# Row maxima of a cross-attention, brought together by a 16-column product of masked maxima and spread by a 4-column product

## The chip, the cores and the metric

The kernel runs as one launch on the 8 cores of one Trainium2 chip. The batch of 32 is split into 4 elements per core; every core runs the same program on its own elements, and no core talks to another. The metric is the device time in microseconds (us) of the slowest core. Engines are named as in the profile: PE (TensorE), PEld (its weight loads), DVE (VectorE), ACT (ScalarE), POOL (GpSimd), SP (SyncE, which only issues transfers here).

## What is computed

One block of three residual layers on x (32 x 64 tokens of 256 features): a cross-attention to a context of 1601 rows, a gated attention in the block itself, and a mixture of 8 experts. The change touches only the cross-attention:

```
q = einsum('bld,dhk->blhk', layernorm(x), wq) + bq          # 16 heads of 16
k = einsum('bld,dhk->blhk', ctx, wk) + bk ;  v = ... wv + bv # 1601 keys
logits = einsum('bqhd,bkhd->bhqk', q / sqrt(16), k) + bias
attn = softmax(logits, axis=-1)
x = x + einsum('bqhd,hdf->bqf', einsum('bhqk,bkhd->bqhd', attn, v), wo) + bo
...
x = x + gated_attention(layernorm(x)) ;  x = x + experts(layernorm(x))
```

All of it is float32. Before the exponential, each row of logits (one query of one head, 1601 keys) has its largest value subtracted; this document is about how that largest value is put together.

## The kernel before, in words

The cross-attention of a core is 32 rounds (NROUND), R = 0 to 31: 4 batch elements x 2 halves of the heads make 8 chunks n, and each chunk has 4 rounds g = 0 to 3. A round scores 32 queries against all keys for four pairs r of heads. The keys of a row lie in four quarters a: PSUM partition 32 a + q holds query q and the keys of quarter a, 416 of them (padded), and each r has a PSUM bank of its own. So one row's maximum lies in four partitions that are 32 apart.

What a round R does, engine by engine. Each engine runs its list in order, and semaphores tie the lists together; there is no scheduler beside the order of the code:

- PE: `turn_tops(R)`, then the 16 score products of the next round (`score(R+1)`, each 32 rows by 32 columns of the array, 416 columns streamed), then `spread_tops(R)`, then the fold of an earlier chunk (g = 3), the projections of keys and values that `events_at(R)` names (line 320, on the whole array), and for g = 1 and 2 the product of the previous chunk's weights with V (`weigh`, line 388). `turn_tops` and `score` both wait for `s_read`, that is, for DVE's four readings of round R.
- DVE: four readings `logits(R, r)` (line 557: bias added, row maximum of each partition into a column of `top`), a 32x32 transposition of half the weights of round R-1 (`turn`, line 572), `largest(R)` (line 564), the other half's `turn`, and for g = 3 the scaling of heads.
- ACT: `keep_spread(R)` copies the spread maxima out of PSUM (line 490), four exponentials with it as the bias (line 496), and copies of projected keys and values in between.

The maxima go this way. `turn_tops` transposes `top` (128 x 4) by a product with the identity into 4 partitions x 128 columns. `largest` takes the maximum over the four quarters there (4 partitions, 128 elements each) and negates it into `neg_row`, 4 x 32. `spread_tops` brings that back to 128 partitions x 4 by four small products, one for each quarter. A float32 product is two passes on PE, so its products show up as twice as many instructions.

`same_query` is a table, same_query[p, q] = 1 where p mod 32 = q; before the change only the fold of heads uses it. It is loaded late on SP's queue.

Of the kernel before, what the change touches and what calls it, by code (L numbers as in the profile page):

```python
# [9 lines left out]
ALU = mybir.AluOpType  # L10
# [3 lines left out]
P = 128  # L14
# [132 lines left out]
def cross_attention(nc, dram, sb, bank, sem, keep):  # L147
# [33 lines left out]
    neg_row = [sb(late, f"neg_row{r}", [P, QR]) for r in range(2)]  # L181
# [8 lines left out]
    folded_at, sums_at, tops_at = slice(P, P + NR * HD), slice(P + NR * HD, P + NR * HD + NR), slice(0, P)  # L190
# [3 lines left out]
    wk_loaded, wv_loaded, x_loaded, wq_loaded = sem("wk_loaded"), sem("wv_loaded"), sem("x_loaded"), sem("wq_loaded")  # L194
    ident_loaded, q_loaded, bo_loaded = sem("ident_loaded"), sem("q_loaded"), sem("bo_loaded")
# [7 lines left out]
    tops_turned, neg_ready, neg_spread, neg_kept = sem("tops_turned"), sem("neg_ready"), sem("neg_spread"), sem("neg_kept")  # L203
# [46 lines left out]
    def sync(sp, meanwhile):  # L250
# [24 lines left out]
        sp.dma_start(same_query[:, :], dram["same_query"]).then_inc(late_loaded, 16)  # L275
# [40 lines left out]
    def tensor(pe, meanwhile):  # L316
# [44 lines left out]
        def turn_tops(R):  # L361
            pe.wait_ge(s_read, NR * (R + 1))
            if R:
                pe.wait_ge(neg_kept, R)
            nc.tensor.matmul(small_bank[0:NR, tops_at], top[R % 2][:, :], ident[:, :], start=True, stop=True).then_inc(tops_turned, 1)  # L365

        def spread_tops(R):
            pe.wait_ge(neg_ready, R + 1)
            for a in range(QS_PARTS):
                last = nc.tensor.matmul(small_bank[a * QR:(a + 1) * QR, spread_at[R % 2]], neg_row[R % 2][0:NR, :],  # L370
                                        ident[0:NR, 0:NR], start=True, stop=True)
            last.then_inc(neg_spread, 1)
# [20 lines left out]
        def fold_heads(n):  # L393

            pe.wait_ge(out_read, n + 1)
            if n == 0:
                pe.wait_ge(late_loaded, 3 * 16)
            for g in range(GROUPS):
                nc.tensor.matmul(out_bank[g * QR:(g + 1) * QR, folded_at], raw_out[n % 2][:, place_of_group(n, g), :],
                                 fold[:, g // 2, :], start=True, stop=True)  # L400
            for g in range(GROUPS):
                last = nc.tensor.matmul(out_bank[g * QR:(g + 1) * QR, sums_at], same_query[:, :],
                                        total[:, (GROUPS * n + g) % TOTALS, :], start=True, stop=True)
            last.then_inc(folded, 1)
# [5 lines left out]
        def step(R):  # L410
            n, g = divmod(R, GROUPS)
            turn_tops(R)
            if R + 1 < NROUND:
                score(R + 1)
            spread_tops(R)
# [29 lines left out]
        score(0)  # L445
        for R in range(NROUND):
            step(R)
# [10 lines left out]
    def scalar(act, meanwhile):  # L458
# [71 lines left out]
        act.dma_start(bk[:, :], dram["bk"]).then_inc(q_loaded, 16)  # L530
        act.wait_ge(xT_filled, 1)
# [18 lines left out]
    def vector(dve, meanwhile):  # L550
# [8 lines left out]

        def largest(R):  # L560
            dve.wait_ge(tops_turned, R + 1)
            if R >= 2:
                dve.wait_ge(neg_spread, R - 1)
            nc.vector.tensor_reduce(neg_row[R % 2][0:NR, :], small_bank[0:NR, tops_at].rearrange("p (a q) -> p q a", a=QS_PARTS),  # L564
# [26 lines left out]
        def step(R):  # L591
            n, g = divmod(R, GROUPS)
            for r in range(NR):
                logits(R, r)
            if R:
                turn(R - 1, 0)
# [28 lines left out]
        split_weights(wv, raw_wv, wv_loaded, 16, 2)  # L625
        for R in range(NROUND):
            step(R)
# [3 lines left out]
        dve.wait_ge(late_loaded, 3 * 16)  # L631
# [914 lines left out]
def laid_out(inputs):  # L1546
# [34 lines left out]
        "same_query": (row[:, None] % QR == np.arange(QR)[None, :]).astype(f),  # L1581
        "qmask": np.where(row[:, None] // HD % 2 == np.arange(2)[None, :], f(HD ** -0.5), f(0)),
# [23 lines left out]
```

## Time and profile before

| | |
|---|---|
| median of 3 runs | 355.71 us (355.68 to 357.43) |
| the profiled execution's own time | 358.31 us |
| its span on its slowest core (core 6) | 356.4 us (the others 351.8 to 353.7) |
| PE busy | 323.2 us, 91% of the span |
| DVE busy | 259.4 us, 73% |
| ACT busy | 225.5 us, 63% |
| DMA, mean | 110 GB/s |

How to read it: the span runs from a core's first to its last instruction; the execution's time is 1.9 us longer. Busy shares are averages over the whole program: the cross-attention with its 32 rounds ends at about 190 us, the gated attention and the experts follow. Matmuls are pipelined, so a product's record covers its way through the array as well as its streaming. The granted clock of PE is a share of full speed; 1.00 is 2.4 GHz and 0.50 is 1.2 GHz.

### The profile page before, as it was taken

The page shows a single profiled execution, that of the slowest core. Times are in us where ns is not written, and L with a number is a line of the kernel's source. Part 1 is how long each engine was busy: PE and PEld are TensorE (multiplying, and loading weights), DVE is VectorE, ACT ScalarE, POOL GpSimd, SP SyncE. Part 2 cuts the span into 40 slices and gives each one's busy share as a digit, 9 for nine tenths or more (in the row PEclk, how much of TensorE's full clock was granted, in tenths as well). Part 3 has the DMA queues.
Part 4 walks back from the last instruction along what each step waited for, and adds up shares of the span by engine and source line. Part 5 has one row for each costly group of instructions (what it writes and reads, how often), then busy time and mean ns, then how long its engine had stood idle before and what let it go on. Part 6 is the DMA issues. An engine that isn't in the chain of part 4 may idle for free.

```text
span 356.4 us, 9952 instructions; the slowest of 8 cores (351.8 to 356.4 us)
## 1 busy us (share of the span) xinstructions
PE 323.2 (91%) x4064; PEld 273.9 (77%) x4064; DVE 259.4 (73%) x619; ACT 225.5 (63%) x664; POOL 37.6 (11%) x38
## 2 busy tenths in 40 slices
PE   1659999999999999997598869999999999999997
PEld 0537877776777778784377647888899999999996
DVE  2534888899979998789965556576248879998862
ACT  2525789887978788786553616548444977865460
POOL 1010054050213204000220001000000000000000
PEclk9966999999999999999589969999999999999999
DMA  6991392030302030005616070006037655664000
GB/s 152 313 298 50 84 342 83 4 90 3 99 4 90 2 99 5 2 2 122 247 23 217 2 243 0 0 3 210 28 120 251 189 181 209 235 237 120 0 2 29
DMA packets 21356, 39.08 MB, mean 110 GB/s; under 512 B 2752, under 2 KB 15168, under 8 KB 21184
## 3 DMA queue, kind: packets, MB, share of 16 engines
q1 hardware_dynamic: 20608, 38.19, 33.3%
q8 instruction: 32, 0.52, 0.6%
q10 hardware_dynamic: 704, 0.27, 0.3%
q14 instruction: 12, 0.10, 0.1%
HBM read 38.19 MB, written 0.26 MB: 108 GB/s over the span
## 4 chain that ended last, share of the span: by engine, by line
PE 82%; DVE 8%; issue 3%; DMA 3%; ACT 1%; SPq 1%; POOL 0%; DVEq 0%; ACTq 0%
PE bank L320 20%; PE bank L1332 11%; PE bank L1293 11%; PE bank L388 7%; PE bank L357 6%; PE bank L788 5%; PE bank L853 4%; DMA raw_c<-in_ctxT 3%; DVE probs L557 3%; PE bank L365 2%; PE bank L1275 2%; PE bank L815 2%; DVE PT L572 2%; PE bank L1315 2%; PE bank L370 2%
## 5 line engine op out<-in xcount | busy, mean ns | idle before, releaser
L496 ACT ACTIVATE probs<-probs,neg_max 128x416 f32<-128x416 f32 x128 | 81.0, 634 | 1.0
L557 DVE CUSTOM_DVE_ANT_0 probs<-bank,bias 128x416 f32<-128x416 f32 x128 | 67.8, 585 | 7.0 <-PE bank L357 5.8
L572 DVE STREAM_TRANSPOSE PT<-probs 128x832 f32<-128x832 f32 x64 | 66.2, 1034 | 7.5 <-PE bank L388 6.7
L1373 ACT ACTIVATE h_raw<-bank,b 128x256 f32<-128x256 f32 x56 | 25.1, 534 | 14.9 <-PE bank L1293 14.9
L357 PE MATMUL bank<-KT,QM 32*32 32x416 f32 x1024 | 33.5, 555 | 0.8 <-ACT KT L474 0.8
L1192 DVE TENSOR_TENSOR w_low<-raw_w,w_high 128x2048 fp32r<-128x2048 f32 x14 | 32.0, 2287 | 1.0 <-ACT w_high L1349 0.8
L1293 PE MATMUL bank<-allT_high,w_high 128*128 128x256 f32 x112 | 31.6, 282 | 0.0
L1332 PE MATMUL bank<-w_high,hT_high 128*128 128x256 f32 x112 | 31.5, 281 | 0.0
L1332 PE MATMUL bank<-w_high,hT_low 128*128 128x256 f32 x112 | 31.4, 281 | 0.0
L1332 PE MATMUL bank<-w_low,hT_high 128*128 128x256 f32 x112 | 31.4, 281 | 0.0
L1293 PE MATMUL bank<-allT_high,w_low 128*128 128x256 f32 x112 | 31.4, 280 | 0.0
L1293 PE MATMUL bank<-allT_low,w_high 128*128 128x256 f32 x112 | 31.3, 279 | 0.0
L320 PE MATMUL bank<-wv_high,cT_high 128*128 128x256 f32 (+1 forms) x104 | 30.9, 297 | 0.0
L320 PE MATMUL bank<-wv_high,cT_low 128*128 128x256 f32 (+1 forms) x104 | 29.1, 280 | 0.0
L490 ACT COPY neg_max<-bank 128x4 f32<-128x4 f32 x32 | 5.2, 162 | 37.9 <-PE bank L370 37.7
L320 PE MATMUL bank<-wv_low,cT_high 128*128 128x256 f32 (+1 forms) x104 | 29.1, 280 | 0.0
L320 PE MATMUL bank<-cT_high,wk_high 128*128 128x384 f32 (+2 forms) x64 | 24.7, 386 | 3.6 <-ACT KT L474 1.9
L388 PE MATMUL bank<-PT,V 128*32 128x128 f32 (+1 forms) x832 | 27.3, 284 | 0.3 <-DVE PT L572 0.3
L293 POOL TENSOR_TENSOR cT_low<-raw_c,cT_high 128x768 fp32r<-128x768 f32 (+1 forms) x12 | 22.7, 1917 | 38.0 <-ACT cT_high L463 38.0
L977 ACT ACTIVATE A<-bank,a_neg_top 128x64 f32<-128x64 f32 x64 | 19.2, 330 | 11.2 <-DVE a_neg_top L965 11.2
L1373 ACT ACTIVATE hT_high<-bank,b 128x256 fp32r<-128x256 f32 x56 | 25.5, 549 | 0.0
L370 PEld LDWEIGHTS bank<-ident,neg_row 4*32 4x32 f32 x256 | 10.2, 105 | 19.8 <-DVE neg_row L564 14.4
(148 smaller groups left out, 756.3 us busy)
## 6 DMA issues: line engine op xcount, KB each, us to landing
raw_w<-in_w SPq DMA_DIRECT2D x16, 1024.0 KB, 7.2
bias<-in_bias SPq DMA_DIRECT2D x8, 832.0 KB, 13.8
raw_c<-in_ctxT SPq DMA_DIRECT2D x8, 417.0 KB, 5.0
raw_c<-in_ctxT SPq DMA_DIRECT2D x8, 384.0 KB, 4.9
a_wo<-in_a_wo SPq DMA_DIRECT2D x1, 2048.0 KB, 10.3
a_wq<-in_a_wq SPq DMA_DIRECT2D x1, 1536.0 KB, 12.2
b<-in_b SPq DMA_DIRECT2D x1, 1024.0 KB, 4.7
a_wk<-in_a_wk SPq DMA_DIRECT2D x1, 512.0 KB, 5.3
```

The costliest lines, as they stand in the source:

```text
L293: nc.gpsimd.tensor_tensor(cT[1][:, k, cols], raw_c[:, k, cols], cT[0][:, k, cols].bitcast(F32), ALU.subtract).then_inc(c_ready, 1)
L320: last = nc.tensor.matmul(to, left(k, x), right(k, y), start=(i == 0), stop=(i == len(todo) - 1))
L357: last = nc.tensor.matmul(score_bank[r][a * QR:(a + 1) * QR, 0:ST * QR], QM[rows, c, b, h2, at:at + QR], keys_of(n)[rows, :, a, :], start= ...
L388: last = nc.tensor.matmul(out_bank[r * PR:(r + 1) * PR, 0:P], V[b % 2][0:rows, t, (NR * c + r) * PR:(NR * c + r + 1) * PR], turned_for(n, ...
L496: nc.scalar.activation(probs[R % 2][:, r, :], probs[R % 2][:, r, :], ACT.Exp, bias=neg_max[R % 2][:, r:r + 1], accum_out=total[:, R % TOTA ...
L557: nc.vector.tensor_tensor_reduce(probs[R % 2][:, r, :], score_bank[r][:, 0:ST * QR], bias[:, R % ROUNDS, r, :], 1.0, LOWEST, ALU.add, ALU. ...
L572: nc.vector.transpose(PT[:, slot_of(R) // 2, slot_of(R) % 2, parts, :].rearrange("p r q -> p (r q)"), probs[R % 2][:, parts, :].rearrange( ...
L977: last = nc.scalar.activation(A[r][:, h, :], score_bank[m % 2][:, h * LQ:(h + 1) * LQ], ACT.Exp, bias=neg_top[r][:, h:h + 1], accum_out=to ...
L1192: engine.tensor_tensor(w[1][:, :, :], raws[n][e % 2][:, :, :], w[0][:, :, :].bitcast(F32), ALU.subtract).then_inc(w_low[n], 1)
L1293: last = nc.tensor.matmul(to, left(k, x), right(k, y), start=(i == 0), stop=(i == len(todo) - 1))
L1332: last = nc.tensor.matmul(down_to(e, j), hT[r][x][:, f, j * P:(j + 1) * P], w2[r][y][:, f, :], start=(f == 0 and i == 0), stop=(f == FC - ...
L1373: last = nc.scalar.activation(to[:, half, :], up_bank[q][:, half * TOK:(half + 1) * TOK], ACT.Relu, bias=b1[:, e, 2 * q + half:2 * q + hal ...
```

## The change

The transposition of the maxima goes. Instead DVE multiplies the 128 x 4 maxima by a table `own_quarter` (own_quarter[p, a] = 1 where p div 32 = a) into `apart`, 128 x 16: each partition's four maxima stand in the four columns of its quarter, and zero elsewhere. A product with `same_query` as the weights (128 rows, 32 columns) and `apart` streamed (16 columns) then sums over partitions, which puts the four quarters of a query side by side in one of 32 partitions. `largest` takes the maximum over them on 32 partitions x 16 elements, and a product with a table `spread` as the weights (32 rows, 128 columns) and 4 columns streamed brings it to all 128 partitions. Three tables are loaded on ACT's queue at the start, `same_query` moves there from SP's, and PE and DVE wait for them once before the first round. On PE, the first of the two products now stands behind `score(R+1)`, not ahead of it.

```diff
-    neg_row = [sb(late, f"neg_row{r}", [P, QR]) for r in range(2)]
+    own_quarter, spread = sb(late, "own_quarter", [P, QS_PARTS]), sb(late, "spread", [QR, P])
+    apart = [sb(late, f"apart{r}", [P, QS_PARTS, NR]) for r in range(2)]
+    neg_row = [sb(late, f"neg_row{r}", [QR, NR]) for r in range(2)]
...
-        sp.dma_start(same_query[:, :], dram["same_query"]).then_inc(late_loaded, 16)
...
-        def turn_tops(R):
-            pe.wait_ge(s_read, NR * (R + 1))
+        def tops_side_by_side(R):
+            pe.wait_ge(tops_apart, R + 1)
             if R:
                 pe.wait_ge(neg_kept, R)
-            nc.tensor.matmul(small_bank[0:NR, tops_at], top[R % 2][:, :], ident[:, :], start=True, stop=True).then_inc(tops_turned, 1)
+            nc.tensor.matmul(small_bank[0:QR, tops_at], same_query[:, :], apart[R % 2][:, :, :], start=True, stop=True).then_inc(tops_beside, 1)
 
         def spread_tops(R):
             pe.wait_ge(neg_ready, R + 1)
-            for a in range(QS_PARTS):
-                last = nc.tensor.matmul(small_bank[a * QR:(a + 1) * QR, spread_at[R % 2]], neg_row[R % 2][0:NR, :],
-                                        ident[0:NR, 0:NR], start=True, stop=True)
-            last.then_inc(neg_spread, 1)
+            nc.tensor.matmul(small_bank[:, spread_at[R % 2]], spread[:, :], neg_row[R % 2][:, :], start=True, stop=True).then_inc(neg_spread, 1)
...
         def step(R):
             n, g = divmod(R, GROUPS)
-            turn_tops(R)
             if R + 1 < NROUND:
                 score(R + 1)
+            tops_side_by_side(R)
             spread_tops(R)
...
         score(0)
+        pe.wait_ge(tables_loaded, 3 * 16)
...
         act.dma_start(bk[:, :], dram["bk"]).then_inc(q_loaded, 16)
+        act.dma_start(own_quarter[:, :], dram["own_quarter"]).then_inc(tables_loaded, 16)
+        act.dma_start(same_query[:, :], dram["same_query"]).then_inc(tables_loaded, 16)
+        act.dma_start(spread[:, :], dram["spread"]).then_inc(tables_loaded, 16)
...
+        def part_tops(R):
+
+            dve.wait_ge(s_read, NR * (R + 1))
+            if R >= 2:
+                dve.wait_ge(tops_beside, R - 1)
+            nc.vector.tensor_tensor(apart[R % 2][:, :, :], top[R % 2][:, :].rearrange("p (x r) -> p x r", x=1).to_broadcast([P, QS_PARTS, NR]),
+                                    own_quarter[:, :].rearrange("p (a x) -> p a x", x=1).to_broadcast([P, QS_PARTS, NR]),
+                                    ALU.mult).then_inc(tops_apart, 1)
+
         def largest(R):
-            dve.wait_ge(tops_turned, R + 1)
+            dve.wait_ge(tops_beside, R + 1)
             if R >= 2:
                 dve.wait_ge(neg_spread, R - 1)
-            nc.vector.tensor_reduce(neg_row[R % 2][0:NR, :], small_bank[0:NR, tops_at].rearrange("p (a q) -> p q a", a=QS_PARTS),
+            nc.vector.tensor_reduce(neg_row[R % 2][:, :], small_bank[0:QR, tops_at].rearrange("q (a r) -> q r a", a=QS_PARTS),
                                     AX.X, ALU.max, negate=True).then_inc(neg_ready, 1)
...
                 logits(R, r)
+            part_tops(R)
             if R:
                 turn(R - 1, 0)
             largest(R)
```

PE around the maxima of round 5 (from the last projection of round 4 to the first of round 5; L320 are projections, L357 the scores of round 6, L365 `turn_tops`, L370 `spread_tops`), before:

```order
L320 MATMUL bank<-wv_high,cT_low 128x256
L365 MATMUL bank<-ident,top_82 4x128 [waits neg_kept,s_read]
L357 MATMUL bank<-KT,QM 32x416 [waits s_read]
L357 MATMUL bank<-KT,QM 32x416 x15
L370 MATMUL bank<-ident,neg_row_84 32x4 [waits neg_ready]
L370 MATMUL bank<-ident,neg_row_84 32x4 x3
L320 MATMUL bank<-wv_high,cT_high 128x256 [waits c_projection_kept,c_ready]
```

The same place of the changed kernel (L322 are the projections, L359 the scores, L367 `tops_side_by_side`, L371 `spread_tops`):

```order
L322 MATMUL bank<-wv_high,cT_low 128x256
L359 MATMUL bank<-KT,QM 32x416 [waits s_read]
L359 MATMUL bank<-KT,QM 32x416 x15
L367 MATMUL bank<-apart_86,same_query 32x16 [waits neg_kept,tops_apart]
L371 MATMUL bank<-neg_row_88,spread 128x4 [waits neg_ready]
L322 MATMUL bank<-wv_high,cT_high 128x256 [waits c_projection_kept,c_ready]
```

Ahead of the 16 score products nothing is left, and behind them stand two products one after the other, of which the second waits for DVE's answer to the first.

DVE in the same round (the last of the four readings, then the two transpositions with the maximum in between), before:

```order
L557 ISA probs_68,top_82<-bank,bias 128x416 [waits s_filled]
L557 ISA top_82 128x1
L572 STREAM_TRANSPOSE PT<-probs_67 128x832 [waits exp_done]
L564 TENSOR_REDUCE neg_row_84<-bank 4x32 [waits neg_spread,tops_turned]
L572 STREAM_TRANSPOSE PT<-probs_67 128x832 [waits exp_done]
```

and of the changed kernel:

```order
L560 ISA probs_68,top_82<-bank,bias 128x416 [waits s_filled]
L560 ISA top_82 128x1
L568 TENSOR_TENSOR apart_86<-top_82,own_quarter 128x16 [waits tops_beside,s_read]
L584 STREAM_TRANSPOSE PT<-probs_67 128x832 [waits exp_done]
L576 TENSOR_REDUCE neg_row_88<-bank 32x4 [waits neg_spread,tops_beside]
L584 STREAM_TRANSPOSE PT<-probs_67 128x832 [waits exp_done]
```

One instruction is added ahead of the first transposition; the maximum keeps its place between the two, and what it waits for on PE now comes behind the scores.

## Rows read from the trace of the kernel before

**Rows 1.** The page: its first line, and the chain that ended last by engine.
```profile
span 356.4 us, 9952 instructions; the slowest of 8 cores (351.8 to 356.4 us)
PE 82%; DVE 8%; issue 3%; DMA 3%; ACT 1%; SPq 1%; POOL 0%; DVEq 0%; ACTq 0%
```

**Rows 2.** Busy time by stretch: bounds, length, PE PEld DVE ACT POOL, clock, DMA.
```profile
50.00:71.00 21.00, 20.76 (x361) 16.34 (x362) 18.43 (x47) 18.00 (x52) 4.08 (x3) 1.00 0.27 93
...
168.00:180.00 12.00, 8.08 (x145) 4.76 (x145) 10.95 (x31) 5.63 (x19) 2.35 (x3) 0.58 0.56 200
```

**Rows 3.** Timeline of PE, round 5: start, us, line, out<-in, array tile, shape.
```profile
55.19 0.28 PE L320 MATMUL bank<-wv_high,cT_low 128*128 128x256 f32 x1
55.40 0.38 PE L365 MATMUL bank<-ident,top 128*4 128x128 f32 x2
55.71 0.98 PE L357 MATMUL bank<-KT,QM 32*32 32x416 f32 x32
56.44 0.45 PE L370 MATMUL bank<-ident,neg_row 4*32 4x4 f32 x8
56.81 0.38 PE L320 MATMUL bank<-wv_high,cT_high 128*128 128x256 f32 x1
```

**Rows 4.** Timeline of PE's weight loads, round 5.
```profile
56.15 0.10 PEld L370 LDWEIGHTS bank<-ident,neg_row 4*32 4x32 f32 x1 [0.21 <-DVE neg_row L564]
```

**Rows 5.** Timeline of DVE, round 5.
```profile
55.82 0.28 DVE L564 TENSOR_REDUCE neg_row<-bank 4x32 f32<-4x128 f32 x1 [0.52 <-PE bank L365]
56.03 1.02 DVE L572 STREAM_TRANSPOSE PT<-probs 128x832 f32<-128x832 f32 x1
57.18 0.59 DVE L557 CUSTOM_DVE_ANT_0 probs<-bank,bias 128x416 f32<-128x416 f32 x1
```

**Rows 6.** Timeline of PE, from round 3: where rounds begin, and one weighing.
```profile
46.03 0.38 PE L365 MATMUL bank<-ident,top 128*4 128x128 f32 x2
...
50.00 0.38 PE L365 MATMUL bank<-ident,top 128*4 128x128 f32 x2 [0.17 <-DVE top L557]
...
58.42 1.74 PE L388 MATMUL bank<-PT,V 128*32 128x128 f32 x56
59.97 0.38 PE L365 MATMUL bank<-ident,top 128*4 128x128 f32 x2
60.28 0.98 PE L357 MATMUL bank<-KT,QM 32*32 32x416 f32 x32
...
65.19 0.38 PE L365 MATMUL bank<-ident,top 128*4 128x128 f32 x2
...
70.95 0.38 PE L365 MATMUL bank<-ident,top 128*4 128x128 f32 x2
...
74.86 0.38 PE L365 MATMUL bank<-ident,top 128*4 128x128 f32 x2
```

**Rows 7.** Timelines of DVE and PE, round 7 (g = 3).
```profile
65.52 1.04 DVE L572 STREAM_TRANSPOSE PT<-probs 128x832 f32<-128x832 f32 x1 [1.21 <-PE bank L388]
66.48 0.24 DVE L564 TENSOR_REDUCE neg_row<-bank 4x32 f32<-4x128 f32 x1
...
66.78 0.24 PE L370 MATMUL bank<-ident,neg_row 4*32 4x4 f32 x8 [0.22 <-DVE neg_row L564]
66.94 0.32 PE L399 MATMUL bank<-fold,raw_out 128*32 128x64 f32 x8
```

**Rows 8.** Single lines: count, shortest/median/longest in ns; the page's group of L557; a timeline row of loads.
```profile
L370 PE MATMUL bank<-ident,neg_row x256: 161/168/209, 28.9 to 187.6; 4*32 4x4 f32 x128
L564 DVE TENSOR_REDUCE neg_row<-bank x32: 236/278/279, 27.6 to 187.2; 4x32 f32<-4x128 f32 x32
L578 DVE RECIPROCAL inverse<-bank x8: 130/131/182, 67.6 to 203.4; 128x4 f32<-128x4 f32 x8
L557 DVE CUSTOM_DVE_ANT_0 probs<-bank,bias 128x416 f32<-128x416 f32 x128 | 67.8, 585 | 7.0 <-PE bank L357 5.8
187.97 0.52 PEld L796 LDWEIGHTS bank<-a_wg,a_xnT 128*128 128x128 f32 x4
```

More of the change, by code:

```diff
@@ L189, in cross_attention @@
     score_bank, proj_bank, out_bank, small_bank = bank[0:4], bank[4:6], bank[6], bank[7]
-    folded_at, sums_at, tops_at = slice(P, P + NR * HD), slice(P + NR * HD, P + NR * HD + NR), slice(0, P)
+    folded_at, sums_at, tops_at = slice(P, P + NR * HD), slice(P + NR * HD, P + NR * HD + NR), slice(0, QS_PARTS * NR)
     spread_at = [slice(P + NR * r, P + NR * (r + 1)) for r in range(2)]
@@ L194, in cross_attention @@
     wk_loaded, wv_loaded, x_loaded, wq_loaded = sem("wk_loaded"), sem("wv_loaded"), sem("x_loaded"), sem("wq_loaded")
+    tables_loaded = sem("tables_loaded")
     ident_loaded, q_loaded, bo_loaded = sem("ident_loaded"), sem("q_loaded"), sem("bo_loaded")
@@ L202, in cross_attention @@
     s_filled, s_read = sem("s_filled"), sem("s_read")
-    tops_turned, neg_ready, neg_spread, neg_kept = sem("tops_turned"), sem("neg_ready"), sem("neg_spread"), sem("neg_kept")
+    tops_apart, tops_beside, neg_ready, neg_spread, neg_kept = sem("tops_apart"), sem("tops_beside"), sem("neg_ready"), sem("neg_spread"), sem("neg_kept")
     exp_done, turned = sem("exp_done"), sem("turned")
@@ L396, in fold_heads @@
             if n == 0:
-                pe.wait_ge(late_loaded, 3 * 16)
+                pe.wait_ge(late_loaded, 2 * 16)
             for g in range(GROUPS):
@@ L625, in vector @@
         split_weights(wv, raw_wv, wv_loaded, 16, 2)
+        dve.wait_ge(tables_loaded, 3 * 16)
         for R in range(NROUND):
@@ L630, in vector @@
         turn(NROUND - 1, 1)
-        dve.wait_ge(late_loaded, 3 * 16)
+        dve.wait_ge(late_loaded, 2 * 16)
         meanwhile(dve, ROUNDS, 1)
@@ L1581, in laid_out @@
         "same_query": (row[:, None] % QR == np.arange(QR)[None, :]).astype(f),
+        "own_quarter": (row[:, None] // QR == np.arange(QS_PARTS)[None, :]).astype(f),
+        "spread": (np.arange(QR)[:, None] == row[None, :] % QR).astype(f),
         "qmask": np.where(row[:, None] // HD % 2 == np.arange(2)[None, :], f(HD ** -0.5), f(0)),
```

## The prediction

> **What bounds the kernel now.** I read the page first. The profiled execution took 358.31 us with a span of 356.4 us, and PE holds 82% of the chain that ended last [rows 1]; DVE has 8%. By stretches the cross-attention is tighter than that average says: between 50 and 71 us PE is busy 20.76 of 21.00 us at a granted clock of 1.00 (2.4 GHz), DVE 18.43 and ACT 18.00 [rows 2]. So PE sets the pace, DVE follows with an eighth to spare, and whatever keeps PE waiting in a round is paid 32 times.
>
> Then I read one round in the timelines, round 5. PE starts `turn_tops` at 55.40, the scores at 55.71, `spread_tops` at 56.44 and the next projection at 56.81 [rows 3]: 1.41 us from the first to the last. In the middle DVE takes the maximum at 55.82 [rows 5], and its answer lets the weights of `spread_tops` load at 56.15 [rows 4], while the scores still stream. The whole exchange PE, DVE, PE costs PE nothing, since the scores lie over it. That is the cover to watch.
>
> **What the change does, part by part.** It shortens PE's own work (no transposition of 128 columns, one spreading product in place of four), but moves the first product behind the scores. The question to DVE is then asked when the scores are over, and behind the answer PE's list has nothing to do but wait. I work out the path from the start of the scores, S, to the next projection, in four pieces.
>
> (a) From S to the first product. The scores use 32 x 32 tiles of the array, the new product 128 rows x 32 columns. Before, the next product on the scores' own tiles began 0.73 after S (56.44 - 55.71), and the next one on the whole array 1.10 after S (56.81 - 55.71) [rows 3]; these are the bounds. I take 0.91. The scores' records end 0.98 after S, and a record ends about 0.17 after its product stops streaming, as the 4-column products with a median of 0.168 show [rows 8]: streaming ends at 0.81. A further 0.10 goes with the change of shape: the last projection begins at 55.19 and streams for 0.28 - 0.17 = 0.11, that is to 55.30, but `turn_tops` begins at 55.40 [rows 3].
>
> The Trainium skill, TensorEngine Tiling (Array Packing), section Key Properties, says that changing the tiling mode drains TensorE, while different tiles of one mode run side by side. By it the new product must wait for all the scores, which speaks against this change; the trace's 0.10 at such a switch agrees. Were there no such wait, 0.73 would hold and my sum below would come out at about half.
>
> (b) From the product to DVE. `turn_tops` starts 0.42 before DVE's maximum (55.40 to 55.82) [rows 3, 5] with two passes of 128 columns; that is the upper bound. The lower is one 4-column product's 0.168 [rows 8] plus about 0.05 to be seen by the other engine (DVE's 0.28 from 55.82 ends at 56.10, PE loads at 56.15 [rows 4, 5]): 0.22. Two passes of 16 columns are nearest to the lower end, with a second pass to issue: 0.27.
>
> (c) The maximum. 128 elements per partition take 0.236 to 0.279 us, and a reciprocal of 4 elements out of PSUM 0.131 [rows 8]; 16 elements lie between, near the lower: 0.16, bounds 0.13 and 0.28, and 0.05 to be seen by PE.
>
> (d) The spreading product to the next projection. Without the scores beside them the eight small products before needed 0.17 (66.78 to 66.94) [rows 7], the lower bound. The new weights have 128 columns, loaded twice: four such loads take 0.52 in all [rows 8], (0.52 - 0.19) / 3 = 0.11 apart if one lasts about 0.19. Two loads of that, a little less for the last, and 0.10 for the change of shape give 0.29; twice 0.19 and a little is the upper bound, 0.40.
>
> Sum: 0.91 + 0.27 + 0.16 + 0.05 + 0.29 = 1.68 us, between 1.30 and 2.25 with all bounds at one end. Before it was 1.41 with `turn_tops` in it.
>
> **What it comes to, by kinds of round.** The pattern repeats every eight rounds; I count rounds 4 to 11.
>
> Rounds that follow a projection (4, 5, 9). Without `turn_tops` the scores start where it started, so a round is longer by 1.68 - 1.41 = 0.27. Three of them: 0.81.
>
> Rounds that follow a weighing (6, 10). There `turn_tops` cost less. The weighing ends at 58.42 + 1.74 = 60.16, its last product of some 0.28 began at 59.88, and the scores began at 60.28 [rows 6]: 0.40 later, against 0.52 behind a projection (55.19 to 55.71). Behind either, the scores alone would start some 0.21 later (0.11 of streaming and 0.10 of changing shape). So the removal saves 0.19, not 0.31, and a round loses 0.39. Two of them: 0.78.
>
> Rounds with g = 3 (7, 11). DVE's transposition waits for the weighing and starts at 65.52, and the maximum follows it at 66.48, although the round began at 65.19 [rows 6, 7]. The new product reaches DVE at 65.19 + 0.91 + 0.27 = 66.37, in time. What the shorter maximum gains, (d) gives back: 0.
>
> The short round (8). It takes PE 74.86 - 70.95 = 3.91 us [rows 6], and here DVE becomes the bound. Its loop is new: scores, product, maximum, second transposition, four readings, and only then the next scores. From S to the maximum 1.18; to the transposition 0.10 (it was 0.21, 55.82 to 56.03, with a maximum 0.12 longer); to the readings 1.15 (56.03 to 57.18) [rows 5]; four readings of 67.8 / 128 = 0.53 [rows 8], 2.12; 0.06 to be seen: 4.61. The round loses 0.70.
>
> Eight rounds lose 2.29, rounds 4 to 27 thus 6.9 us. Rounds 0 to 2 are paced by PE, the first at half the clock: 0.54 + 0.27 + 0.27; round 3 is short (46.03 to 50.00 [rows 6]) and loses 4.61 - 3.97 = 0.64: 1.7 together. Rounds 28 to 31 I put at half the eight's rate, 1.15, less 0.3 for the last, which has no scores and keeps the gain of shorter products: 0.8. Total 9.4 us.
>
> What I cost at nothing. The multiplication on DVE waits for the last reading to finish, then runs on 128 x 16; some 0.2 us with the lost overlap. Behind it queue the first transposition and the maximum, for which PE waits. A transposition holds DVE for 0.96 (65.52 to 66.48) [rows 7]; behind the multiplication it ends some 1.0 to 1.1 after S, and the product's result comes at 1.18: the scores cover it. In rounds with g = 3 the transposition waits for PE for 1.21 us anyway. Uncovered it would cost 32 x 0.2 = 6.4 us. ACT's bias comes later with the spreading product, but ACT has 3 us to spare in 21 [rows 2]. The tables' small transfers stand behind four others on ACT's queue and are wanted only behind the first scores; `same_query` leaves SP's list, where nothing waits for what moves up. The single wait for tables comes behind the first scores and I take it as met.
>
> So the changed kernel's profiled execution would be 358.31 + 9.4 = 367.7 us, and from the median of the runs shown, 355.71, it is 365.1 us (2.6% slower). An effect below 0.5%, about 1.8 us, could not be told from no change on this kernel.
>
> **The rivals.**
>
> Not slower: the product slips in beside the end of the scores. If it begins at 0.73 like the old `spread_tops` and every other piece takes its lower bound, the path is 1.30. Rounds 4, 5 and 9 then gain 0.11 each, 6 and 10 lose 0.01, 7 and 11 gain about 0.2, and round 8 still loses 0.47 to DVE's loop: -0.24 in eight, about -1.1 us in all, 354.6 us. It decides as soon as the path is below about 1.40. For it speaks that the old small products did run at 56.44; against it that they used the scores' own tiles, and the 0.10 at each change of shape.
>
> DVE sets the pace and the wait is slack. Then only DVE's own list counts: 0.2 more for the multiplication, 0.12 less for the maximum, 0.08 x 32 = 2.6 us, 358.3 us. For it speaks that PE waited for DVE ahead of round 4 (0.17 at 50.00 [rows 6]); against it PE's 20.76 busy of 21.00 us [rows 2].
>
> The clock falls. PE now idles some 0.5 us in every round. Between 168 and 180 us, where it was busy only 8.08 of 12 us, the granted clock was 0.58 in the mean [rows 2]. Should half the clock last for eight rounds more, with the scores at twice 0.98 and the projections doubled, some 1.5 us a round come on top: 12 us, 377 us. Against it: PE's idle pieces stay far shorter than there.
>
> **How the numbers follow.** Chances: forecast 0.75, beside the scores 0.08, DVE's pace 0.10, clock 0.05, none of these 0.02. Halfway from my values to all the lower bounds the path is 1.49: three rounds lose 0.08, two 0.20, two gain 0.1, the short one loses 0.55, that is 1.0 in eight and 4 us in all, 359.7; DVE's pace lies at 358.3, so the range begins at 358.3. A quarter of the way to the upper bounds the path is 1.82: 0.41 three times, 0.53 twice, 0.1 twice, 0.8, that is 3.3 in eight and some 13 us, 369; I end it at 370. Below and above stand the rival of 354.6 and the clock. Slower by over 0.5% are the forecast nearly whole, DVE's pace and the clock: 0.88; within 0.5% 0.08, from the first rival's upper part and the forecast's lowest; faster 0.04.
>
> **What would show it.** Right: PE's spreading product waits for DVE's maximum in nearly every round, some 0.4 us each; the first product begins about 0.9 after the scores; the maximum lasts about 0.16; the stretch from 50 us to the end of the 24th round grows by some 6 us, nothing after 200 us changes but its start. Wrong: a first product at 0.73, no wait ahead of the spreading product, or a round 8 that stays below 4.3 us.

## The result, and the profile after

The changed kernel takes 371.99 us (median) against 355.69 us before: a ratio of 1.0442 (95% interval 1.039 to 1.0495), 16.3 us slower. One of its four executions took 411.28 us, with the four cores of one die at a lower granted clock; the ratios, here and below, leave such executions out. The forecast was 365.1 us with a range up to 370.0. The direction and the mechanism held, the size did not: 9.4 us were forecast.

The page of the changed kernel (profiled execution 371.0 us), first line and chain by engine, beside [rows 1]:

```profile
span 369.1 us, 9633 instructions; the slowest of 8 cores (365.5 to 369.1 us)
...
PE 70%; DVE 11%; issue 2%; ACT 0%; POOL 0%; DVEq 0%
```

PE has fewer instructions (3872, where it had 4064), yet the span is longer, and its share of the chain fell from 82 to 70%: the chain now runs more often through what PE waits for. Busy time by stretch, the columns of [rows 2]:

```profile
50.00:71.00 21.00, 19.57 (x330) 15.20 (x301) 17.95 (x48) 16.05 (x46) 3.91 (x2) 1.00 0.27 80
168.00:180.00 12.00, 8.66 (x191) 5.03 (x183) 10.85 (x30) 6.85 (x24) 0.00 (x0) 1.00 0.61 167
180.00:200.00 20.00, 15.90 (x202) 11.36 (x203) 13.53 (x42) 9.67 (x30) 4.93 (x7) 0.57 0.30 83
```

In the first row PE, which had been busy for 20.76 of 21.00 us, now has 1.4 us of gaps, with DVE and ACT less busy than before too: nothing else became the bound, PE waits. In the last row the granted clock is 0.57. Round 5 on PE, its weight loads and DVE, to be laid beside [rows 3 to 5]:

```profile
55.22 0.28 PE L322 MATMUL bank<-wv_high,cT_low 128*128 128x256 f32 x1
55.43 0.98 PE L359 MATMUL bank<-KT,QM 32*32 32x416 f32 x32
56.34 0.23 PE L367 MATMUL bank<-apart,same_query 128*32 128x16 f32 x2
56.94 0.38 PE L371 MATMUL bank<-neg_row,spread 32*128 32x4 f32 x2 [0.36 <-DVE neg_row L576]
57.25 0.39 PE L322 MATMUL bank<-wv_high,cT_high 128*128 128x256 f32 x1
...
56.94 0.29 PEld L371 LDWEIGHTS bank<-neg_row,spread 32*128 32x128 f32 x2 [0.46 <-DVE neg_row L576]
...
56.72 0.16 DVE L576 TENSOR_REDUCE neg_row<-bank 32x4 f32<-32x16 f32 x1 [1.12 <-PE bank L367]
```

From the start of the scores (L359) to the next projection it is 57.25 - 55.43 = 1.82 us. PE asks at 56.34, DVE begins its answer at 56.72, PE goes on at 56.94, and no work of PE lies over these 0.60 us. The waits between 20 and 200 us, summed (total, times, longest), show the same for nearly every round; the last line is the kernel before, between 20 and 190 us:

```profile
DVE neg_row L576 <- PE bank L367: 22.8, 23, 4.1
PE bank L371 <- DVE neg_row L576: 10.6, 31, 0.4
PE bank L359 <- DVE top L560: 9.9, 9, 3.8
...
PE bank L370 <- DVE neg_row L564: 1.6, 6, 0.4
```

The second row is 0.34 us in each of 31 rounds, in a place where the kernel before waited in six. A round with g = 3, beside [rows 7], and then the short round 8, from one start of the scores to the next:

```profile
66.39 0.99 PE L359 MATMUL bank<-KT,QM 32*32 32x416 f32 x32
67.32 0.23 PE L367 MATMUL bank<-apart,same_query 128*32 128x16 f32 x2
67.89 0.38 PE L371 MATMUL bank<-neg_row,spread 32*128 32x4 f32 x2 [0.34 <-DVE neg_row L576]
68.20 0.32 PE L398 MATMUL bank<-fold,raw_out 128*32 128x64 f32 x8
...
72.25 0.98 PE L359 MATMUL bank<-KT,QM 32*32 32x416 f32 x32
...
76.87 0.99 PE L359 MATMUL bank<-KT,QM 32*32 32x416 f32 x32 [0.27 <-DVE top L560]
```

The single lines that answer to [rows 8] (count, shortest/median/longest in ns):

```profile
L371 PE MATMUL bank<-neg_row,spread x64: 247/268/370, 27.0 to 201.7; 32*128 32x4 f32 x64
L576 DVE TENSOR_REDUCE neg_row<-bank x32: 143/161/164, 26.8 to 201.3; 32x4 f32<-32x16 f32 x32
L568 DVE TENSOR_TENSOR apart<-top,own_quarter x32: 174/176/947, 24.7 to 195.6; 128x16 f32<-128x16 f32 x32
```

Where the time went, by the start of single rounds' scores (the n-th group of L357 or L359 in PE's timeline, median over the eight cores, us):

| | before | after | later by | forecast |
|---|---|---|---|---|
| scores of round 5 | 46.66 | 48.94 | 2.3 | 1.4 |
| of round 13 | 85.82 | 90.91 | 5.1 | 3.7 |
| of round 21 | 124.51 | 132.93 | 8.4 | 6.0 |
| of round 29 | 165.34 | 177.04 | 11.7 | 8.3 |
| end of the span | 353.10 | 367.50 | 14.4 | 9.4 |

The forecast counts rounds from `turn_tops`; here the scores are counted, which lose the 0.31 us of `turn_tops` ahead of them, so 0.31 is taken off in all rows but the last. So every eight rounds lost about 3.1 us where 2.29 were forecast, and the last rounds with what follows 2.7 where it was 1.1.

### The profile page after: what moved, and what is told of

Read it like the earlier page. It is cut to its first block, busy times and chain, and to the rows that moved or that the text cites. A ratio compares the mean times of both kernels' runs of the same rounds, so it can differ in the third digit from the quotient of the medians.

```text
span 369.1 us, 9633 instructions; the slowest of 8 cores (365.5 to 369.1 us)
## 1 busy us (share of the span) xinstructions
PE 328.6 (89%) x3872; PEld 277.5 (75%) x3872; DVE 265.9 (72%) x651; ACT 226.0 (61%) x664; POOL 37.5 (10%) x38
## 4 chain that ended last, share of the span: by engine, by line
PE 70%; DVE 11%; issue 2%; ACT 0%; POOL 0%; DVEq 0%
PE bank L322 11%; PE bank L1346 11%; PE bank L1307 11%; PE bank L359 6%; PE bank L387 6%; PE bank L802 6%; DVE probs L560 4%; PE bank L867 4%; DVE PT L584 3%; PE bank L1289 2%; PE bank L829 2%; PE bank L1329 2%; PE bank L371 2%; PE bank L367 2%; PE bank L854 2%
## 5 line engine op out<-in xcount | busy, mean ns | idle before, releaser
L359 PE MATMUL bank<-KT,QM 32*32 32x416 f32 x1024 | 33.8, 555 | 10.8 <-DVE top L560 9.9
L322 PE MATMUL bank<-wv_high,cT_high 128*128 128x256 f32 (+1 forms) x104 | 31.0, 298 | 0.0
L322 PE MATMUL bank<-wv_high,cT_low 128*128 128x256 f32 (+1 forms) x104 | 29.1, 280 | 0.0
L322 PE MATMUL bank<-wv_low,cT_high 128*128 128x256 f32 (+1 forms) x104 | 29.1, 280 | 0.0
L387 PE MATMUL bank<-PT,V 128*32 128x128 f32 (+1 forms) x832 | 28.5, 292 | 0.3 <-DVE PT L584 0.3
L322 PE MATMUL bank<-cT_high,wk_high 128*128 128x384 f32 (+2 forms) x64 | 25.1, 392 | 1.4 <-DVE cT_low L636 1.4
L387 PEld LDWEIGHTS bank<-PT,V 128*32 128x32 f32 (+1 forms) x832 | 23.8, 117 | 3.2 <-issue 1.3
```

Source lines behind the costliest of these rows:

```text
L322: last = nc.tensor.matmul(to, left(k, x), right(k, y), start=(i == 0), stop=(i == len(todo) - 1))
L359: last = nc.tensor.matmul(score_bank[r][a * QR:(a + 1) * QR, 0:ST * QR], QM[rows, c, b, h2, at:at + QR], keys_of(n)[rows, :, a, :], start= ...
L387: last = nc.tensor.matmul(out_bank[r * PR:(r + 1) * PR, 0:P], V[b % 2][0:rows, t, (NR * c + r) * PR:(NR * c + r + 1) * PR], turned_for(n, ...
```

## Experiments

Four theories are told apart. **A**: the loss is the exchange PE, DVE, PE, which now stands behind the scores with nothing under it. **B**: the new operations cost by themselves. **C**: part of it is a longer stretch at the half clock near the end. **D**: another engine sets the pace, so the exchange is slack.

**1. The old order with the new operations.**

```diff
+            tops_side_by_side(R)
             if R + 1 < NROUND:
                 score(R + 1)
-            tops_side_by_side(R)
             spread_tops(R)
```

> The changed kernel with its first product put back ahead of the next round's scores; masked multiplication, 16-column product and one-product spread stay. Theory A (the loss is the exchange PE, DVE, PE that now stands behind the scores with nothing under it): the wait of the spread product for the row of maxima (0.36 us in each round) goes, the way from the first product to the next projection is again about 0.3 + 0.9 + 0.3 = 1.5 us, and what stays above the kernel before is the multiplication of 0.16 to 0.18 us ahead of the first product, in the rounds where TensorE waits for the maxima: 356 to 361 us. Theory B (the new operations cost by themselves: the multiplication, stretched beside GpSimd, and the products of other shapes): 366 us or more. Theory C (the clock in the last rounds makes some 3 us of the loss): the half clock ends earlier than in the changed kernel, by about as much as the pace before it recovers.

Measured: 361.23 us, ratio 1.0145 (1.0112 to 1.0178), at the upper end of theory A's range. One line's place is worth 10.8 us of the 16.3. The rest is the new operations, as the timeline of PE at the end of round 6 shows:

```profile
64.49 0.21 PE L367 MATMUL bank<-apart,same_query 128*32 128x16 f32 x2
64.72 0.99 PE L359 MATMUL bank<-KT,QM 32*32 32x416 f32 x32
65.96 0.38 PE L371 MATMUL bank<-neg_row,spread 32*128 32x4 f32 x2 [0.24 <-DVE neg_row L576]
66.27 0.32 PE L398 MATMUL bank<-fold,raw_out 128*32 128x64 f32 x8
```

From the spread to the next product it is 0.31 us, against 0.17 in [rows 7]. And where nothing is waited for, this spread starts 0.91 us after the scores (60.37 against 59.46 one round earlier), the old one 0.73 [rows 3]. The multiplication is paid here too, where it stands ahead of the scores: in rounds 6 and 14 it lasts 1.8 to 1.9 us, the product waits for it, and from the scores before it to those behind it 0.98 us more pass than in the kernel before (medians over the cores).

**2. The new order with the old operations.**

```diff
-            turn_tops(R)
             if R + 1 < NROUND:
                 score(R + 1)
+            turn_tops(R)
             spread_tops(R)
```

> The kernel before with its 128-column transposing product moved behind the next round's scores, nothing else. Theory A: the way from the start of the scores to the next projection becomes 0.91 (scores) + 0.4 (product until VectorE starts) + 0.2 (largest) + 0.37 (spread by four products) = 1.9 us against 1.4 from the product to the projection before, so some 0.4 to 0.5 us in each of about 28 rounds: 367 to 372 us. Theory B: the old operations in the new order cost nothing new, 355 to 358 us.

Measured: 373.32 us, ratio 1.0497 (1.0478 to 1.0516), 1.3 us above theory A's range. PE and DVE in one round:

```profile
61.30 1.00 PE L357 MATMUL bank<-KT,QM 32*32 32x416 f32 x32
62.23 0.38 PE L365 MATMUL bank<-ident,top 128*4 128x128 f32 x2
62.98 0.24 PE L370 MATMUL bank<-ident,neg_row 4*32 4x4 f32 x8 [0.37 <-DVE neg_row L564]
63.15 0.46 PE L320 MATMUL bank<-cT_high,wk_high 128*128 128x418 f32 x1
...
62.65 0.28 DVE L564 TENSOR_REDUCE neg_row<-bank 4x32 f32<-4x128 f32 x1 [0.68 <-PE bank L365]
```

The path is 1.85 us, nearly that of the changed kernel, with not one new operation and no added table in it. With the first run it makes a square: 355.8 us (both old), 361.2 (operations new), 373.3 (order new), 372.0 (both new). The order alone costs 17.5 us with the old operations and 10.8 with the new ones; the operations cost 5.4 in the old order and give back 1.3 in the new one. Theory A holds; of B a third is left, and only in the old order.

**3. A cover put over the exchange.**

```diff
             tops_side_by_side(R)
+            for event in events_at(R)[:1]:
+                project(*event)
             spread_tops(R)
...
-            for event in events_at(R):
+            for event in events_at(R)[1:]:
                 project(*event)
```

> The changed kernel with the round's first projection put between the first product and the spread product. Theory A: the projection (0.85 to 1.3 us) covers the exchange, the 0.36 us wait of the spread product goes in the 24 rounds or so that have a projection, which is 0.36 x 24 = 9 us, but the exponentials start a projection later, so some of it is given back where ScalarE or VectorE then set the round: 359 to 365 us. Theory B: 370 us or more.

Measured: 382.81 us, ratio 1.0775 (1.0725 to 1.0826), a miss by far. The wait ahead of the spread is gone, but the exponentials start a projection later. The largest wait of ScalarE in this kernel (core 4, 20 to 176 us) and a start of the scores on PE:

```profile
ACT neg_max L492 <- PE bank L371: 53.8, 25, 8.2
...
68.05 0.99 PE L359 MATMUL bank<-KT,QM 32*32 32x416 f32 x32 [1.17 <-ACT KT L476]
```

PE now waits 1.17 us for a copy of keys that ScalarE makes only behind its exponentials; between 20 and 176 us its waits for ScalarE's copies add up to 10.3 us, where the changed kernel has 0.8 between 20 and 200. The spread is what all of ScalarE's round hangs on; work put ahead of it is paid there. What covers the exchange must stand ahead of the spread without making it later, as the scores did.

**4. The spread by four small products again, in the new order, and 5. in the old one.**

```diff
-            nc.tensor.matmul(small_bank[:, spread_at[R % 2]], spread[:, :], neg_row[R % 2][:, :], start=True, stop=True).then_inc(neg_spread, 1)
+            for a in range(QS_PARTS):
+                last = nc.tensor.matmul(small_bank[a * QR:(a + 1) * QR, spread_at[R % 2]], ident[0:QR, 0:QR], neg_row[R % 2][:, :],
+                                        start=True, stop=True)
+            last.then_inc(neg_spread, 1)
```

> The changed kernel, its order kept, with the spread made by four 32x32 products in place of one 32x128 product. Theory A (the whole way from the scores to the projection is uncovered, so each of its pieces counts in full): the spread's start to the next projection falls from 0.31 to 0.17 us, as the four-product spread shows after a wait in the kernel with only the order moved; 0.14 us in each of 32 rounds is 4.5 us: 367 to 369 us. Rival D (the row of maxima, VectorE or ScalarE set the pace, and the spread's own time is not on the path): 371 us or more.

Measured: 368.25 us, ratio 1.0313 (1.0277 to 1.0349): 3.7 us less than the changed kernel by the medians, 4.6 by the ratios; 4.5 were expected. One round on PE:

```profile
58.98 0.24 PE L367 MATMUL bank<-apart,same_query 128*32 128x16 f32 x2
59.57 0.24 PE L372 MATMUL bank<-neg_row,ident 32*32 32x4 f32 x8 [0.36 <-DVE neg_row L579]
59.74 0.39 PE L322 MATMUL bank<-wv_high,cT_high 128*128 128x256 f32 x1
```

From the spread to the projection it is 0.17 us in place of 0.31. On a path with no cover these 0.14 us are paid in every round, which speaks against D.

> The kernel of the restored order, with the spread made by four 32x32 products (weights a 32x32 identity, one for each row quarter, as in the kernel before) in place of one 32x128 product. Theory A: the spread then has the array shape of the scores ahead of it and can start in their last pass, as in the kernel before (0.24 us where nothing was waited for): 0 to 0.1 us less in each round, 355 to 360 us, and not above the restored order by more than its uncertainty. Theory B: no closer to the kernel before than the restored order, since the multiplication stays: 366 us or more.

Measured, with the first product ahead of the scores as well: 358.39 us, ratio 1.0086 (1.0053 to 1.0119), 2.8 us less than the first run. There the array shape decides where the spread starts: 0.72 to 0.84 us after the scores with four 32x32 products, 0.91 with one 32x128 product (medians over cores in rounds 1 to 5). 2.6 us above the kernel before are left for the multiplication ahead of the first product and what goes with it; run 9 does without it.

**6. The multiplication without its mask.** The product then sums four quarters' maxima.

```diff
-            nc.vector.tensor_tensor(apart[R % 2][:, :, :], top[R % 2][:, :].rearrange("p (x r) -> p x r", x=1).to_broadcast([P, QS_PARTS, NR]),
-                                    own_quarter[:, :].rearrange("p (a x) -> p a x", x=1).to_broadcast([P, QS_PARTS, NR]),
-                                    ALU.mult).then_inc(tops_apart, 1)
+            nc.vector.tensor_copy(apart[R % 2][:, :, :],
+                                  top[R % 2][:, :].rearrange("p (x r) -> p x r", x=1).to_broadcast([P, QS_PARTS, NR])).then_inc(tops_apart, 1)
```

> The changed kernel with the masked multiplication replaced by a copy of the maxima into all four places; the mask is left out, so the row gets sums of four quarters' maxima. Theory A (order): the multiplication lies beside the scores and costs nothing except in the 7 or 8 rounds where it is stretched to 0.8 to 0.95 us beside GpSimd's subtraction and the transposition behind it starts late: if an instruction with one SBUF input is not stretched, 0.6 us x 7 is at most 4 us, and half of that is hidden behind the scores: 369 to 372 us. Theory B (the new operations make the loss): 366 us or less.

Measured: 371.2 us, ratio 1.0413 (1.0377 to 1.045): no different from the changed kernel. But the copy is stretched as the multiplication was (here the copy's line on the slowest core):

```profile
L568 DVE COPY apart<-top x32: 174/175/1005, 25.5 to 196.6; 128x16 f32<-128x16 f32 x32
```

So the run does not price the stretching; it shows that the mask itself costs nothing in the new order.

**7. TensorE kept busy near the end**, in the changed kernel (behind rounds 27 and 28) and 8. the same in the kernel before.

```diff
+            if R in (NROUND - 5, NROUND - 4):
+                pe.wait_ge(neg_kept, R + 1)
+                for x in range(6 if R == NROUND - 5 else 13):
+                    nc.tensor.matmul(small_bank[:, 2 * P:3 * P], ident[:, :], ident[:, :], start=True, stop=True)
```

> The changed kernel with TensorE kept busy in its two long waits for the maxima near the end: 6 products of 128x128 by 128 columns behind the round that ends at about 176 us, 13 behind the next one, written where nothing reads. Theory C (some 3 us of the loss are a longer stretch at the half clock between 180 and 200 us): the granted clock stays at 1.00 there, the 48 products of L387 near 188 us take 1.5 instead of 2.7 us, and the time falls by 3 to 5 us: 367 to 369 us. Against it: VectorE, at 4.5 of 5 us, sets the pace there, and nothing comes of it: 371 to 373 us.

Measured: 369.93 us, ratio 1.0363 (1.0324 to 1.0402): 2.1 us less by the medians, 2.8 by the ratios, short of the 3 to 5 expected. In the changed kernel the clock falls to the half at 181.9 us, in the second of two waits of TensorE for DVE (1.59 and 3.78 us); these are now filled. The two waits, and under them the row of this run for the stretch that had the clock at 0.57:

```profile
177.58 0.99 PE L359 MATMUL bank<-KT,QM 32*32 32x416 f32 x32 [1.59 <-DVE top L560]
183.50 1.70 PE L359 MATMUL bank<-KT,QM 32*32 32x416 f32 x32 [3.78 <-DVE top L560]
...
180.00:200.00 20.00, 16.96 (x288) 13.04 (x286) 17.86 (x54) 11.24 (x36) 4.93 (x7) 1.00 0.38 122
```

> The kernel before with TensorE kept busy in its two long waits for the maxima near the end (6 products of 128x128 by 128 columns at about 163 us, 13 at about 166 us, written where nothing reads). Theory C (the half clock after these waits costs time in the kernel before too): the granted clock stays at 1.00 between 160 and 180 us, where it was 0.74 in the mean, and the time falls by 1 to 2.5 us against the kernel before: a ratio of 0.993 to 0.997. Against it: VectorE, 18.8 of 20 us busy there, sets the pace: 0.999 to 1.002.

Measured: 354.6 us, ratio 0.9947 (0.9926 to 0.9969): it beats both kernels, by 0.5% the one before. Its stretch from 160 us, and under it that of the kernel before:

```profile
160.00:180.00 20.00, 18.03 (x384) 12.49 (x370) 19.72 (x55) 12.12 (x41) 3.09 (x5) 1.00 0.47 165
```

```profile
160.00:180.00 20.00, 14.36 (x302) 8.64 (x301) 18.73 (x52) 11.62 (x40) 2.35 (x3) 0.75 0.55 165
```

The clock stays up in both kernels that are filled. That the gain stays small fits DVE's 19.72 of 20 us busy, which leaves a faster PE little to gain. Theory C holds for some 2 us, not for the whole.

**9. Side by side without a multiplication**, in the order before, with the four small spreads.

```diff
-            part_tops(R)
...
-            nc.tensor.matmul(small_bank[0:QR, tops_at], same_query[:, :], apart[R % 2][:, :, :], start=True, stop=True).then_inc(tops_beside, 1)
+            for a in range(QS_PARTS):
+                last = nc.tensor.matmul(small_bank[0:QR, a * NR:(a + 1) * NR], ident[:, a * QR:(a + 1) * QR], top[R % 2][:, :],
+                                        start=True, stop=True)
+            last.then_inc(tops_beside, 1)
```

> The order of the kernel before (first product ahead of the scores); the multiplication is gone, and the maxima come side by side by four products of 4 columns, each with a 128x32 slice of the identity as weights (the array shape of the products of L387 ahead of it); the largest is read from 32x16; the spread is four 32x32 products. Theory A: nothing of the new operations is then on the way except the first product: 0.2 us until the scores start instead of 0.31, no multiplication, VectorE's part 0.12 instead of 0.28 us: 351 to 355 us, no slower than the kernel before. Theory B (bringing the maxima side by side costs by itself): above 357 us.

Measured: 357.72 us, ratio 1.0031 (1.0009 to 1.0052), a miss. The four products of 4 columns are no shorter than two passes of 128 columns:

```profile
55.90 0.39 PE L368 MATMUL bank<-top,ident 128*32 128x4 f32 x8
56.23 0.98 PE L359 MATMUL bank<-KT,QM 32*32 32x416 f32 x32
...
56.33 0.16 DVE L572 TENSOR_REDUCE neg_row<-bank 32x4 f32<-32x16 f32 x1 [0.18 <-PE bank L368]
```

0.33 us until the scores start, where `turn_tops` took 0.31 [rows 3], and 0.43 until DVE starts, where it was 0.42 [rows 3, 5]. DVE's shorter maximum lies under the scores, so nobody gains from it. Against run 5 the multiplication's going, with the other product in place of the masked one, is worth 0.55% by the ratios, 2 us.

**10. The maximum taken earlier in rounds with g = 3**, in the kernel before.

```diff
+            if g == 3:
+                largest(R)
             if R:
                 turn(R - 1, 0)
-            largest(R)
+            if g != 3:
+                largest(R)
```

> The kernel before with one line of VectorE's list moved: in rounds with g = 3 the largest value is taken ahead of the first transposition, not behind it. Theory A (what counts is the time from the start of the scores to the spread; in these rounds it is 1.21 to 1.27 us in the kernel before and 0.72 in the others, since the largest stands behind a transposition that waits for the weighing): the 0.5 us go in 7 rounds, 3 us less, a ratio of 0.990 to 0.994. Rival D (the transposition, now later by some 0.3 us, makes VectorE late in the short round that follows): 0.997 to 1.003.

Measured: 359.34 us, ratio 1.0087 (1.0052 to 1.0122), a miss that ends on the other side. The wait ahead of the spread did go (0.70 to 0.72 us from the scores to the spread in these rounds), but in rounds 11 and 19 it came back one step later. PE at round 11 and the start of the next, in the kernel before:

```profile
81.38 0.24 PE L370 MATMUL bank<-ident,neg_row 4*32 4x4 f32 x8 [0.29 <-DVE neg_row L564]
...
84.69 0.38 PE L365 MATMUL bank<-ident,top 128*4 128x128 f32 x2 [0.46 <-DVE top L557]
```

and in this kernel:

```profile
80.42 0.45 PE L370 MATMUL bank<-ident,neg_row 4*32 4x4 f32 x8
...
84.39 0.38 PE L365 MATMUL bank<-ident,top 128*4 128x128 f32 x2 [0.92 <-DVE top L557]
```

What PE gained, it waits longer for DVE's readings: in these two rounds D is right, and from scores to scores they are 0.10 us longer. Rounds 7, 15 and 23 did become some 0.3 us shorter (medians over the cores). But in the profile round 3 loses 0.9 us: with no weighing to wait for, DVE now waits 2.08 us for PE's product before it transposes, and is late with the next readings. The median over cores of the span is 0.7 us longer there; why the timed runs lose 3 us is not settled.

**11. Runs 9 and 10 together, without the added tables, and 12. that with TensorE kept busy.**

> The kernel before with its first product made as four products of 4 columns with slices of the identity as weights, the largest read from 32x16, four 32x32 spread products, and the largest ahead of the first transposition in rounds with g = 3; no table is moved or added. Theory A: the 3 us of the moved largest, and 0.06 us in each round from the shorter first part, which the four products alone showed between rounds 2 and 30: a ratio of 0.985 to 0.993. Theory B: above 1.000.

Measured: 359.42 us, ratio 1.0093 (1.0061 to 1.0125), as theory B had it: the loss of run 10, and no gain of run 9.

> The same with TensorE kept busy in the two long waits near the end. Theory C: the half clock between 160 and 180 us goes, and the time falls by another 1 to 2.5 us: a ratio to the kernel before of 0.980 to 0.990. Against it: the same as without, within 0.002.

Measured: 355.8 us, ratio 0.9993 (0.9971 to 1.0014). Keeping TensorE busy gives 3.6 us here, against 2.1 and 1.4 by the medians in the other two pairs; all three have the same sign.

## Why the prediction was right in kind and wrong in size

**The mechanism, right.** The wait of the spread for DVE, forecast at some 0.4 us in nearly every round, is there (0.36 in round 5). Runs 1 and 2 put the loss on the order of two lines.

**Piece (a), 0.91 forecast, 0.91 measured** (55.43 to 56.34). That it comes later than the 0.73 of the old spread goes with its array shape, which is another than the scores': in runs 1 and 5, on the same place behind the scores, a 32x128 product starts after 0.91 us and 32x32 products after as little as 0.72; the 128x4 one of run 2 starts after 0.93 (61.30 to 62.23). The rule of the Trainium skill, TensorEngine Tiling (Array Packing), Key Properties, that a change of tiling mode drains TensorE, agrees with the 0.19 us between 0.91 and 0.72.

**Piece (b), 0.27 forecast, 0.38 measured** (56.34 to 56.72): the step that failed in the path. I had put two passes of 16 columns near the lower bound, one 4-column product. But from PE's start to DVE's start it is 0.42 for two passes of 128 columns in the kernel before [rows 3, 5] and in run 2, 0.38 for two passes of 16, and 0.43 for eight of 4 in run 9. The width is worth 0.04 of it; nearly all is there whatever the width, and I should have taken it from the wide product's row.

**Pieces (c) and (d) held**: the maximum 0.161 in the median (0.16 forecast), with what PE needs to see it 0.22 (0.21), the spread 0.31 (0.29). The path is thus 1.82 in place of 1.68. Counted from scores to scores, a round that ends with a weighing was to lose 1.68 - 1.10 - 0.19 = 0.39; the four of these in eight (9, 10, 13 and 14) lost 0.52 to 0.58 us. With 0.14 each that is 0.56 of the 0.85 us by which eight rounds exceeded the forecast (3.14 against 2.29), 1.7 us of the 2.5 in rounds 4 to 27. Of the other 0.8 some 0.7 lie in rounds 7, 15 and 23 (g = 3), 0.24 each: the 0 forecast for them is 0.12 us less when counted from scores to scores (`turn_tops` costs 0.19 ahead of them, 0.31 behind), and they took 0.12 more. Their path grew by the same 0.14; the remaining 0.1 of each stays open.

A path of 1.82 is what the range's upper end was worked out from, with 3.3 us in eight rounds and some 369 us. Eight rounds did lose 3.14, so the mis-sized piece alone stays inside the range. What carries the time past 370 lies mostly in the first and the last rounds, where the clock was at its half for longer than the sum allowed.

**The short round held, rounds 4, 12 and 20 by luck.** The short round takes 4.62 us (72.25 to 76.87; 4.61 forecast). Rounds 4, 12 and 20 lost the 0.27 us forecast, but their path is 1.82 too, 0.41 more than before; 0.14 of it came back among the projections behind it, which the prediction did not have.

**The last rounds, 1.1 forecast (the 0.8, and 0.31 from where it is counted), 2.7 measured: the other step that failed.** The clock, which I had given a chance of 0.05 as a rival for eight rounds, came in part. From the granted clock in stretches of 15 us (twice one minus the clock, times the length), four cores of the changed kernel have 10.2 us at half the clock between 170 and 215 us and four have 16.8 to 17.1; in the kernel before seven have 6.6 to 10.2 between 155 and 200, one 13.5. The time is that of the slowest core, so it pays for the longer kind. Run 7 took 2.1 us of it back.

**The first rounds, 1.4 forecast, 2.3 measured.** Rounds 1 and 2 lost 0.40 and 0.41 us (0.27 forecast), round 0 lost 1.26 (0.54 forecast). In round 0, from the scores of round 1 to those of round 2, six cores of the changed kernel have a mean granted clock of 0.59 to 0.64 and take 7.7 to 8.3 us, the other two have 0.76 and take 7.0 to 7.1; in the kernel before six have 0.74 to 0.77 and take 6.4 to 6.7, two have 0.62 to 0.63 and take 7.6 to 7.7. So most of round 0's excess is a longer time at the half clock. How much of it the change brings about is open: starts differ by 0.7 us between runs of kernels with the same first rounds (46.66 before, 45.97 in run 8, scores of round 5).

**The base.** I took the profiled execution's 358.31 us down to the median by its own excess. That excess goes with the slowest core's half clock at the start, which most cores did not have. The mean granted clock of that core and of another, until 40 us, before:

```profile
0.00:40.00 40.00, 25.50 (x205) 19.31 (x206) 17.83 (x45) 17.26 (x37) 2.69 (x8) 0.83 0.59 181
```

```profile
0.00:40.00 40.00, 27.11 (x264) 22.11 (x265) 21.11 (x54) 20.09 (x45) 3.53 (x9) 0.96 0.68 199
```

So the 9.4 us stood on the right base, 355.71, and the spans' medians over cores differ by 14.4: 9.4 + 0.9 (first rounds) + 2.5 (rounds 4 to 27) + 1.6 (last rounds). Over the timed runs (26 of the kernel before, 3 of the changed one) the cores' medians are 352.3 and 367.5, 15.2 apart, and the time stands 3.7 and 4.5 us above them, since the slowest core sets it; that makes up the 16.

**The multiplication, costed at nothing, held in the new order.** In four to seven rounds of a core it lasts 0.3 to 1.45 us, but in rounds 1 to 27 the product starts 0.91 to 0.93 us after the scores and the path is 1.80 to 1.82 in every one (medians over the cores), also in rounds 6 and 14, where it lasts 0.8 to 0.9: the scores lie over it. In the old order they don't, and there it is paid (runs 1 and 5).

## What to carry to other kernels

An exchange between two engines that seems free is free because of what stands between the question and the answer; move the question behind that work and nearly every round pays for it, with the old operations as with the new ones (here 17.5 us for the order alone with the old, 10.8 with the new). Price the way from one engine to the next from a row of the same kind and do not scale it with the size of the product: 16 columns save 0.04 us against 128. And before a wait is removed, look whether the next engine in the circle is slack, since the wait may only move on, as in runs 3 and 10.

## What the runs showed of the hardware

A small DVE instruction is stretched where it meets GpSimd's long subtraction. The two, in the changed kernel:

```profile
60.13 0.81 DVE L568 TENSOR_TENSOR apart<-top,own_quarter 128x16 f32<-128x16 f32 x1
60.86 1.03 DVE L584 STREAM_TRANSPOSE PT<-probs 128x832 f32<-128x832 f32 x1
...
56.99 3.91 POOL L295 TENSOR_TENSOR cT_low<-raw_c,cT_high 128x834 fp32r<-128x834 f32 x2 [9.36 <-ACT cT_high L463]
```

DVE's 0.176 us became 0.81, until GpSimd was done (56.99 + 3.91 = 60.90), while the readings and transpositions beside the same subtraction keep their 0.59 and 1.02 us. A copy with one input fares the same (run 6: up to 1005 ns on the slowest core, 1.9 us on others).

Nineteen products that compute nothing kept the granted clock at 1.00 between 160 and 180 us, where it had been 0.75 in the mean, and made the kernel before 0.5% faster.
